# Two causal attentions: values matmuls placed one group of row scores later in TensorE's program

## The edit

In the two causal layers the values of the first three quarters are called later. Values 0 go from behind the fourth scores to behind the next row groups (S4, S5) and the output projection; values 1 from behind the sixth scores to behind the next row groups (S8, S9); values 2 from behind the eighth scores to behind the last row groups (S10, S11), right ahead of values 3. The layer without a mask keeps its order.

```diff
                 some_rows(0, 2, 4)
                 if b:
                     scores(b, 3)
-                    values(b, 0)
+                    if not L.causal:
+                        values(b, 0)
                 some_rows(0, 3, 4)
                 if d:
                     project_out(at)
+                if b and L.causal:
+                    values(b, 0)
                 if m:
                     project_v(at)
                 some_rows(1, 0, 3)
                 if b:
                     scores(b, 4)
                     scores(b, 5)
-                    values(b, 1)
+                    if not L.causal:
+                        values(b, 1)
                 some_rows(1, 1, 3)
                 if b:
+                    if L.causal:
+                        values(b, 1)
                     scores(b, 6)
                     scores(b, 7)
-                    values(b, 2)
+                    if not L.causal:
+                        values(b, 2)
                 some_rows(1, 2, 3)
                 if b:
+                    if L.causal:
+                        values(b, 2)
                     values(b, 3)
```

## What the kernel has to compute

```python
# a0: cross attention, head width 8, strictly causal (row 0 sees key 0)
scores = einsum('bhsd,bhtd->bhst', qh, kh) * scale
mask   = triu(ones((S, S), bool), k=0).at[0, 0].set(False)
out    = softmax(where(mask, -inf, scores)) @ vh          # then @ Wo.T + bo
# f0: attention of width 64, head width 4, rope, causal (tril); then top-2 of 8 experts
scores = where(causal, einsum('bhqd,bhkd->bhqk', q, k) / sqrt(HD), -inf)
o      = softmax(scores) @ v                              # then x + o @ w_up
# a1: cross attention, head width 8, rope, no mask; then experts with a capacity
x = x + xattn0(layernorm(x));  x = x + ffn0(layernorm(x))
x = x + xattn1(layernorm(x));  x = x + ffn1(layernorm(x))
```

## Baseline

| | |
|---|---|
| time, median of 3 runs | 916.88 us (914.57 to 917.49) |
| profiled execution, its span | 916.48 us, 914.8 us |
| TensorE matmul busy, whole span | 659.3 us (72%) |
| VectorE, ScalarE, GpSimd busy | 537.0, 385.1, 394.0 us |
| TensorE / VectorE / ScalarE / GpSimd busy in 90 to 120 us (a0) | 27.70 / 22.97 / 17.30 / 18.65 of 30 us |
| the same in 270 to 300 us (f0) | 26.45 / 24.30 / 18.23 / 16.92 of 30 us |
| granted clock of TensorE in both stretches | 1.00 |

### Profiler output for the unedited kernel

How to read it: one execution, slowest core, us unless ns; L and a number is a source line. 1 busy time by engine, 2 the same in 40 slices (tenths; PEclk the granted TensorE clock), 3 DMA queues, 4 the chain that set the end, 5 groups by cost and what they waited for, 6 DMA issues and landing times.

```text
span 914.8 us, 17622 instructions
## 1 busy us (share of the span) xinstructions
PE 659.3 (72%) x5777; PEld 454.0 (50%) x5778; DVE 537.0 (59%) x1425; ACT 385.1 (42%) x656; POOL 394.0 (43%) x598
## 2 busy tenths in 40 slices
PE   1699998836988888535777804888898876199970
PEld 1566766614656665332444403455565545067650
DVE  4878777626788775673333343888888735701113
ACT  1276666522665666213333302456556541033320
POOL 2355564433455443515777613232222001367772
PEclk9999999966899999657999955699999985589995
DMA  7600000000000000101111260000000001021115
GB/s 242 211 8 8 12 6 2 1 1 0 1 2 1 0 2 2 35 12 32 49 47 47 34 188 8 7 6 8 6 6 6 2 1 47 15 47 44 46 46 150
DMA packets 33249, 31.74 MB, mean 35 GB/s; under 512 B 4663, under 2 KB 27530, under 8 KB 33188
## 3 DMA queue, kind: packets, MB, share of 16 engines
q1 hardware_dynamic: 28068, 21.48, 8.0%
q0 software_dynamic: 5120, 9.46, 4.2%
HBM read 21.48 MB, written 10.49 MB: 35 GB/s over the span
## 4 chain that ended last, share of the span: by engine, by line
PE 47%; DVE 22%; issue 11%; POOL 7%; DMA 6%; ACT 5%; SPq 1%; POOLq 0%; DVEq 0%; ACTq 0%
DVE row_max L1015 6%; PE OT L1531 6%; PE W L1477 5%; PE ST L1755 3%; PE W L1459 3%; PE ST L1508 3%; PE ST L1711 3%; ACT PT L790 3%; PE W L1425 2%; PE W L1480 2%; PE OT L1766 2%; POOL PT L584 2%; PE W L1766 2%; DMA PT<-token_rows,in_from 1%; PE W L1566 1%
## 5 line engine op out<-in xcount | busy, mean ns | idle before, releaser
L1015 DVE TENSOR_REDUCE row_max<-W 128x4 f32<-128x512 f32 (+1 forms) x320 | 204.9, 684 | 63.0 <-PE W L1480 43.9
L1477 PE MATMUL W<-KS,QS 96*128 96x256 bf16 (+1 forms) x768 | 134.2, 269 | 26.4 <-DVE KS L1007 7.4
L790 ACT ACTIVATE PT<-ST,exp_shift 128x768 f32<-128x768 f32 x128 | 109.8, 898 | 35.3 <-PE ST L1510 35.1
L1477 PEld LDWEIGHTS W<-KS,QS 96*128 96x128 bf16 x768 | 72.7, 102 | 68.2 <-issue 14.0
L1531 PE MATMUL OT<-PT,VA 128*32 128x256 f32 (+1 forms) x1536 | 89.2, 350 | 14.5 <-POOL PT L581 7.2
L1508 PE MATMUL ST<-QS,KS 128*128 128x256 bf16 x384 | 84.6, 280 | 3.5 <-DVE QS L1034 2.3
L1480 PE MATMUL W<-const_b 128*128 128x128 bf16 x512 | 85.2, 228 | 0.0
L543 POOL TENSOR_TENSOR qk_s<-qk_s,qk_t 128x256 f32<-128x256 f32 (+1 forms) x16 | 15.9, 994 | 140.0 <-DVE qk_t L980 140.0
L790 ACT ACTIVATE PT<-ST 128x1024 f32<-128x1024 f32 x64 | 62.8, 1021 | 26.8 <-PE ST L1512 26.7
L1459 PE MATMUL W<-const_b,parts 128*96 128x128 bf16 x640 | 58.2, 241 | 13.4 <-POOL parts L569 9.2
L1531 PEld LDWEIGHTS OT<-PT,VA 128*32 128x32 f32 x1536 | 40.4, 109 | 50.9 <-POOL PT L581 11.9
(11 more groups left out here) (218 smaller groups left out, 1378.9 us busy)
## 6 DMA issues: line engine op xcount, KB each, us to landing
w_sb<-block_out SPq DMA_DIRECT2D x16, 256.0 KB, 4.4
xcT<-in_ctx SPq DMA_DIRECT2D x16, 128.0 KB, 2.3
w_sb<-in_L_ffn_w SPq DMA_DIRECT2D x2, 1024.0 KB, 6.9
cf_sb<-in_L_ffn_c_fc SPq DMA_DIRECT2D x1, 2048.0 KB, 14.9
token_rows<-tokens SPq DMA_DIRECT2D x8, 256.0 KB, 2.3
block_out<-zero_row SPq DMA_DIRECT2D x1, 2048.0 KB, 9.0
out<-X SPq DMA_DIRECT2D x4, 256.0 KB, 2.3
const_f<-const_c SPq DMA_DIRECT2D x1, 720.5 KB, 7.8
```

What stands on the lines that cost most here:

```text
L790: act.activation(PT[p % 4][:, :, 0:L.cols], ST[p % 2][:, :, 0:L.cols], ACT.Exp, bias=exp_shift[:] if L.causal else 0.0, scale=L.scale).the ...
L1015: dve.tensor_reduce(row_max[:, i, h:h + k], bank[:, 0:k * t].rearrange("p (h t) -> p h t", t=t), AX.X, ALU.max).then_inc(s["w_dve"], 1)
L1477: last = pe.matmul(bank[:, j * t:(j + 1) * t], QS[m.par][0:MROW, h // L.per_group, i * P:(i + 1) * P], KS[m.par][0:MROW, h, 0:t], start=Tr ...
```

## On the chip

New time over old: 1.0053, so slower.

The changed kernel takes 920.21 us (median of 6 runs, 919.37 to 921.45) against 915.41 us for the kernel before in its 6 runs: a ratio of 1.0053, 95% interval 1.0036 to 1.007, so 4.8 us slower. The profiled execution took 919.74 us with a span of 918.0 us.

The account below looks back on a forecast made before the run. TensorE, working in program order, was taken to set the pace in both causal attentions. Seven steps of each layer, 7 x (0.39 + 0.26) = 4.6 us more, gave 921 us, with 8 chances in 10 for 914 to 926.

Parts of the forecast that it names:

- The place and the new wait: Row group S4, first quarter: TensorE would wait for VectorE's K copy, 0.66 us in f0 and 0.42 us in a0.
- That the third quarter's wait would come back at the fourth: Last quarter: a select wait gone at the third values returns at the fourth, since the work around the last scores stays equal.
- The sum of 0.26 us in a0 and 0.39 us in f0 per step: First quarter: S4's new wait less the first values' old wait, 0.42 less 0.16 us in a0, 0.66 less 0.27 in f0.
- the subtraction: First quarter: the old wait of values(0), 0.16 us in a0 and 0.27 us in f0, taken off S4's new wait.
- That nothing gives the loss back: Both causal layers: the 4.6 us delay each step's last scores and are not regained; row maxima end earlier, nobody seen waiting.
- The size of the whole: Whole kernel: seven steps of each layer lose 0.39 plus 0.26 us, 4.6 us more, forecast 921 us.
- The way to a faster time: If K's copy comes earlier or has slack, half of the 13.4 us select waits go: about 910 us; faster has chance 0.17.

## Looking back

### Why the prediction was right in its direction and, in part by luck, in its size

The main cause: moving the first quarter's values (those of the first four of 16 heads) behind the next two row groups uncovered a wait for VectorE's copy of the second half of K. Row group S4, the fifth of twelve, needs the PSUM bank out of which VectorE makes that copy. Before, the first values matmuls ran meanwhile; after the change TensorE stood idle for 0.47 us in a step of a0 and 0.73 us in a step of f0 (a step is one turn of the loop over batches), and its waits for this copy rose from 7.4 to 14.5 us over the run. With only this quarter moved the kernel took 923.32 us against 915.96; with only this quarter put back it took 915.69 us. When VectorE copied only half of the heads, so that the copy ended before S4 was due, the changed order took 911.3 us instead of 920.21, while the old order hardly noticed the halved copy (915.07 us).

- **The place and the new wait: right.** It was forecast that S4 would wait 0.42 us in a0 and 0.66 us in f0 for the copy, in all seven steps of each layer that have both row groups and values; the steps shown waited 0.47 and 0.73 us, and the wait stands in 13 of the 14 steps.
- **That the third quarter's wait would come back at the fourth: right in the middle of the layers.** In a0 the third values waited 0.19 us and the fourth 0.59; after the change the third wait nothing and the fourth 0.96. The last select hangs on the last scores: the last values of this step start 2.64 us behind the start of the last scores matmul before (115.59 to 118.23) and after (116.07 to 118.71). With the second and third quarter moved and the first put back, two middle steps take 37.98 us in a0 and 38.20 in f0, against 37.96 and 38.19 before.
- **The sum of 0.26 us in a0 and 0.39 us in f0 per step: too small, in both of its terms.** Measured per middle step, half of two steps, it is 0.42 us in a0 (38.79 against 37.96) and 0.69 us in f0 (39.57 against 38.19). The wait costs more than the idle time that the profile lists for it: with the halved copy, the same order took 1.21 us less for two steps of a0 (37.58) and 1.57 us less in f0 (38.00), so about 0.6 and 0.8 us per step. And the subtraction failed: a wait of the first values (0.16 us in a0, which the profile puts down to no select, and 0.27 us in f0), read in one step of each layer, was taken off in all of them. Of the six steps behind the first of each layer only two show it, with 0.25 and 0.16 us in a0 and 0.48 and 0.27 us in f0. What the changed order gave back, seen with the halved copy, was half of 37.96 - 37.58, or 0.19 us, per middle step of a0 and 0.10 us in f0. In a0 the first values' wait accounts for 0.08 us of the 0.19; where the rest comes from stays open.
- **That nothing gives the loss back: wrong at the edges.** In the last step of a0 with row groups, which no projections follow, TensorE had waited 0.34 us for the row maxima, of which the prediction said that nobody waits for them. With only the second and third quarter moved this wait goes, and the step takes 17.52 us instead of 17.92; in that kernel the last two steps of f0 are 0.24 and 0.26 us shorter. In the six steps behind the first of each layer, 224.04 us together before, the first quarter moved alone cost 6.8 us and the other two alone gave back 0.9; the full change cost 6.6 us there, some 0.6 of which belong to one step in which the granted clock averaged 0.92 instead of 1.00.
- **The size of the whole: in part luck.** The rise was forecast as 4.6 us and measured as 4.8, but the forecast had too small a cost per step and put the gain at the edges at nothing, two errors that pull in opposite directions. And it was added to 916.88 us, the median of three runs, while six runs gave 915.41. So 921 us came nearer to the measured 920.21 than its terms deserve.
- **The way to a faster time: its condition was named, its reason not shown.** The prediction said the change would gain if the copy of K came earlier, because half of the waits for GpSimd's selects would then go, and give about 910 us. With the copy halved the changed order took 911.3 us, less than every run of the old order with the same copy (median 915.07). But the waits for the selects still sum to 14.8 us there, 13.4 in the kernel before. In the six steps behind the first of each layer, at a granted clock of 1.00, this kernel took 2.25 us less than the kernel before (111.43 against 112.83 us in a0, 110.36 against 111.21 in f0); where the rest of the gain lies is not shown.

The span of the profiled executions grew by 3.2 us only, although the last values matmul of f0 starts 6.8 us later (376.1 against 369.3). What follows it is untouched by the change and took 545.5 us in the execution before and 541.9 us in that after; over the six profiled executions it lies between 541.9 and 545.7 us. The timed runs, 4.8 us apart, average over that.

### What to carry to other kernels

Before moving work away from a wait, look for what it covers where it stands: here the first values matmuls filled the time in which VectorE emptied the bank of the next row group, and moving them paid 0.47 to 0.73 us of idle time in a step for another wait of 0.16 to 0.48 us that stood in only two of the six steps behind the first of each layer. The kernel with only the second and third quarter moved took 915.69 us, level with the kernel before. Only the quarter that uncovers such a bank has to stay, or the copy has to come first. The Trainium skill, page "Perfetto Trace Analysis", section "Matmuls", asks that independent matmul groups rotate through different PSUM banks, so that emptying one overlaps the matmuls of the next. The trace agrees: in the rotation of three banks here the copy, 1.40 us in a0 and 1.65 us in f0, was hidden as long as the first values stood between the item it empties and S4, and no longer. And a wait that hangs on work not moved (the last select, on the last scores) goes to the next instruction that needs it: its sum over the run, 13.4 us before and 14.8 after, says nothing of what moving its readers will bring.

### What the runs showed that was not expected

Steps of the same instructions are not alike: from one L1490 to the next, successive steps in the middle of a0 took 19.13, 18.85, 19.05 and 18.91 us before, and the first values' wait is there in one and not in the next. After the change they took 19.36, 19.37, 19.36 and 19.43 us. What makes the two halves of the loop differ was not tried. A row that is read from one step should be read from its neighbour too.

The granted clock has to be read with it. In the execution after, one step of f0 took 20.39 us and its neighbours 19.76. TensorE had been at a granted clock of 1.00 in the step before it, busy for 16.48 of 19.76 us; in this step it stood at 0.50, its lower level of 1.2 GHz, from 276 to 278.6 us, where a matmul of the transposed scores took 0.42 us instead of 0.27. There the fourth scores ended after the copy, at 278.07 against 277.59, and this is the one step of the 14 in which S4 did not wait for it:

```profile
275.94 1.65 DVE L1007 TENSOR_SCALAR KS<-W,hmask 96x512 bf16<-96x512 bf16 x4
...
277.76 0.31 PE L1510 MATMUL ST<-QS,KS 128*128 128x128 bf16 x1
277.87 0.42 PE L1477 MATMUL W<-KS,QS 96*128 96x256 bf16 x1
```
